# Gated groups, accumulating y transfers and unused products in the two norms of a two-layer block

## The chip, the cores and the metric

One core of a Trainium2 chip runs the whole program. Times are device microseconds of an execution; every kernel runs several times and the median counts. All data are float32 except a few bfloat16 constants.

## What is computed

Two layers follow each other on a stream `x` of 8 batches of 512 rows with 128 channels. Each layer normalises the stream, and adds an attention and a routed feed-forward (FFN) of the normalised rows. The change touches layer 0 and the norms. The part of the reference that matters:

```python
xn = _layernorm(x, axis=-1)
x = x + _L0_attn_ref(xn, ...) + _L0_ffn_ref(xn, ...)
xn = _layernorm(x, axis=-1)
x = x + _L1_attn_ref(xn, ...) + _L1_ffn_ref(xn, ...)

def _L0_ffn_ref(x, router_w, router_b, expert_w, expert_b):
    logits = jnp.einsum('bsd,ed->bse', x, router_w) + router_b
    probs = jax.nn.softmax(logits, axis=-1)
    weights = jnp.max(probs, axis=-1)               # the gate
    top1 = jnp.argmax(probs, axis=-1)
    y_all = jnp.einsum('bsd,eod->bseo', x, expert_w) + expert_b
    y = jnp.take_along_axis(y_all, top1[:, :, None, None], axis=2)[:, :, 0, :]
    return y * weights[:, :, None]
```

## The kernel before

The code is written per engine: each of the five has one list of instructions, and semaphores order them. `x_all` holds the stream on chip, 32 row tiles of 128 rows by 128 channels, four to a batch. `xr_all` holds the normalised row tiles, each with two more columns: a gate (in layer 0 the constant 1) and the row's number. `xnT_all` holds the normalised batches transposed.

**The norms** (`norm_dve`, `norm_act`, `norm0_pe`, `norm1_pe`). VectorE makes statistics for a pair of batches (L519, then six small instructions, L524 to L529), ScalarE the square root (L609), VectorE the reciprocal and the scaled mean (L536, L538, `finished`). Then the row tiles are normalised, on VectorE (L548) or on ScalarE (L617); `ACT_ROWS` says for which batches ScalarE does it. TensorE transposes them into PSUM (L582), ScalarE copies the result to `xnT_all` (L623), and TensorE makes the router's logits of the batch, products with 8 columns (L588). In norm 1 VectorE first adds the layer 0 FFN's result to the stream: `gate * y + x` (L509), with y loaded by SP into two buffers (`y0_loads`, L1176). At the very start of the program TensorE makes 28 products that nobody uses (`unused_products`, L361) while it has nothing else.

**Layer 0.** `routing_dve` finds the expert and the slot of each row. POOL scatters the row tiles, one indirect transfer for each, into `sorted0` in HBM, where the rows of one expert lie together (L759). Meanwhile TensorE, ScalarE and VectorE make the attention's features. The stages of `states` then take the attention batch by batch, up to three in flight (`three`, `two`, `one`), and weave in ten groups of four sorted tiles (`mid`, `behind`). For a group SP loads the sorted rows and, once the result of the group two before is out (`g_yr`), four experts' weights (L837). TensorE transposes and multiplies (L847, L856), VectorE copies the row numbers (L881) and adds the expert's bias (L886), and POOL scatters the four result tiles to their rows in `ydram` (L904), each an indirect transfer. POOL also adds the attention's result to the stream, once a batch (L1148). A stage's queue on POOL is: group `mid`, addition, group `behind`.

**Between the layers.** When POOL's last result tile has landed and the last addition is done, SP issues the y loads. POOL sets up buffers of layer 1 (`attn1_init`, L1256 to L1270), and TensorE, ScalarE and VectorE wait for the end of that (`c_init`) behind norm 1. SP loads `w1`, 2 MB, behind the y loads (L1998). Layer 1 begins with the projections of batch 0 (L1308), which ScalarE takes out of PSUM (L1504, L1510), and with the routing, for which ScalarE makes the exponentials (L737) and VectorE their sums (L683). At the end of the kernel POOL adds the FFN results of layer 1 to the stream by accumulating transfers, 16 of 256 KB (L1976).

Of the kernel before, what the change touches and what calls it, by code (L numbers as in the profile page):

```python
# [22 lines left out]
P = 128  # L23
# [32 lines left out]
def build(nc, d, out, sorted0, sorted1, ydram):  # L56
# [24 lines left out]
    with ctx:  # L81
# [8 lines left out]
        xr_all = sb("xr_all", [P, NT, ROW])  # L90
# [210 lines left out]
        def setup_pool(g):  # L301
# [17 lines left out]
            ch.after(g.memset(xr_all[:, :, C:C + 1], 1.0))  # L319
            ch.after(g.iota(xr_all[:, :, C + 1:C + 2].bitcast(I32), pattern=[[P, NT], [0, 1]], base=0,  # L320
# [159 lines left out]
        start_views(8200)  # L480
        yl = [view(T * C).rearrange("p (t c) -> p t c", t=T) for _ in range(2)]
        s_yl = [sem(f"s_yl{r}") for r in range(2)]
        s_yu = sem("s_yu")
# [7 lines left out]
        ACT_ROWS = [(1, 3, 5), (0, 1, 2, 3, 4, 5, 6)]  # L491
# [7 lines left out]
        def norm_dve(v, layer):  # L499

            def statistics(i):
                ch = Chain(v, s_chain)
                tiles = [i * 2 * T + t for t in range(2 * T)]
                if layer:
                    for t, n in enumerate(tiles):
                        if t % T == 0:
                            v.wait_ge(s_yl[t // T], 16 * (i + 1))
                        xt = flat(x_all, n)
                        ch.after(v.scalar_tensor_tensor(out=xt, in0=yl[t // T][:, t % T, :],  # L509
                                                        scalar=gate[:, 0, n:n + 1], in1=xt,  # L510
                                                        op0=ALU.mult, op1=ALU.add))
# [29 lines left out]
            def rows(i):  # L541
                v.wait_ge(s_rdy, NP2 * layer + i + 1)
                for b in (2 * i, 2 * i + 1):
                    if b in ACT_ROWS[layer]:
                        continue
                    for t in range(T):
                        n = b * T + t
                        ins = v.tensor_scalar(xr_all[:, n, 0:C], flat(x_all, n), rstd[:, n:n + 1], mean[:, n:n + 1],  # L548
                                              ALU.mult, ALU.add)
# [9 lines left out]
            for i in range(1, NP2):  # L559
                statistics(i)  # L560
                if not layer:
# [1548 lines left out]
```

## Time and profile before

| | us |
|---|---|
| median of three runs | 626.19 (625.04 to 631.46) |
| the profiled execution | 626.99 |
| its span, first to last instruction | 623.6 |

| engine | busy in the span, us |
|---|---|
| TensorE (PE) | 500.5 (80%) |
| VectorE (DVE) | 399.9 (64%) |
| ScalarE (ACT) | 295.1 (47%) |
| GpSimd (POOL) | 275.5 (44%) |

The profile is of one execution, in microseconds from the first instruction. PEld is TensorE's loading of weights. The granted clock is a share of 2.4 GHz: it is 1.00 (2.4 GHz) or 0.50 (1.2 GHz) at any moment, and a stretch shows the mean. An engine's idle time counts only where something waits for that engine, so the shares above say little by themselves; the stages have different limits.

### The profile page before, as it was taken

Reading aid. Unit: us, or ns where it says so; the run is one execution under the profiler, and the core shown is the slowest. Engines: PE = TensorE matmul, PEld = TensorE weight load, DVE = VectorE, ACT = ScalarE, POOL = GpSimd, SP = SyncE. Lnnn points to the kernel's source line nnn. Section 1 sums busy time; section 2 is a strip of 40 time slices with the busy share of each in tenths; the row PEclk is TensorE's granted clock in tenths of the full one; section 3 lists DMA queues with packets and bytes.
Section 4 is the critical chain, followed back from the end, with each engine's and each line's share of the span. In section 5 each row is a group of like instructions: output and inputs, shape, how many; then the busy total and the mean of one; then the engine's idle time right before and its main releaser. Section 6 shows DMA issues by size and latency. Waiting matters only on the chain.

```text
span 623.6 us, 19786 instructions
## 1 busy us (share of the span) xinstructions
PE 500.5 (80%) x7185; PEld 414.8 (67%) x7188; DVE 399.9 (64%) x1073; ACT 295.1 (47%) x754; POOL 275.5 (44%) x331
## 2 busy tenths in 40 slices
PE   7795947888603972878888999999899999998975
PEld 3773736787603841555656888898789788977744
DVE  6748876878629358958677275637474756465772
ACT  2523752535504550433435657475756665654420
POOL 7434474468885000776773133232323231423770
PEclk9667978999955566778889899999999999999977
DMA  9999412545413300111113434333325342521795
GB/s 246 186 276 186 90 48 64 152 140 167 145 44 113 124 3 0 53 54 45 55 53 110 140 119 152 94 117 122 126 87 168 96 154 69 166 85 36 88 180 142
DMA packets 80236, 70.10 MB, mean 112 GB/s; under 512 B 7604, under 2 KB 65779, under 8 KB 80142
## 3 DMA queue, kind: packets, MB, share of 16 engines
q1 hardware_dynamic: 62528, 50.87, 30.3%
q0 software_dynamic: 15072, 16.90, 11.9%
q10 hardware_dynamic: 2542, 1.08, 0.7%
q8 instruction: 59, 0.97, 0.7%
q14 instruction: 35, 0.29, 0.2%
HBM read 22.73 MB, written 23.22 MB: 74 GB/s over the span
## 4 chain that ended last, share of the span: by engine, by line
PE 59%; DVE 22%; issue 7%; ACT 6%; DMA 2%; SPq 2%; POOL 1%; DVEq 1%; ACTq 0%; POOLq 0%
PE psum L1887 9%; PE psum L1876 9%; PE psum L1374 4%; PE psum L1308 3%; PE psum L1419 3%; PE psum L1429 3%; PE psum L588 2%; PE psum L1397 2%; PE psum L919 2%; PE psum L1389 2%; PE psum L1044 2%; PE psum L582 2%; PE psum L1290 2%; PE psum L1404 2%; PE psum L1301 2%
## 5 line engine op out<-in xcount | busy, mean ns | idle before, releaser
L1949 POOL DMA_INDIRECT ydram<-xnT_all,f_id x71 | 69.3, 976 | 175.5 <-DVE f_id L1922 116.5
L759 POOL DMA_INDIRECT sorted<-xr_all,slot x96 | 96.2, 1002 | 49.1 <-issue 26.5
L1907 ACT ACTIVATE xr_all<-psum,b1T 128x128 f32<-128x128 f32 x284 | 81.3, 372 | 29.5 <-PE psum L1876 27.6
L1887 PE MATMUL psum<-w,xr_all 128*128 x568 | 76.9, 278 | 3.8 <-DVE xnT_all L1930 3.4
L1876 PE MATMUL psum<-xr_all 128*128 128x128 f32 x568 | 76.9, 279 | 0.0
L1887 PEld LDWEIGHTS psum<-w,xr_all 128*128 128x128 f32 x568 | 69.0, 192 | 5.7 <-issue 5.6
L1930 DVE TENSOR_TENSOR xnT_all<-psum,b_bc 128x128 f32<-128x128 f32 x71 | 20.7, 292 | 81.0 <-PE psum L1887 75.9
L1876 PEld LDWEIGHTS psum<-xr_all 128*128 128x128 f32 x568 | 70.1, 194 | 3.1 <-issue 2.7
L1578 ACT ACTIVATE arena<-arena 128x512 f32<-128x512 f32 x32 | 20.2, 630 | 65.8 <-DVE arena L1665 65.8
L904 POOL DMA_INDIRECT ydram<-xnT_all,arena x40 | 40.8, 1020 | 20.9 <-DVE xnT_all L886 10.3
L582 PE MATMUL psum<-ident,xr_all 128*128 128x128 f32 x64 | 15.6, 394 | 31.4 <-ACT xr_all L617 26.4
L1397 PE MATMUL psum<-arena 128*128 128x128 f32 (+3 forms) x64 | 23.7, 495 | 15.3 <-DVE arena L1645 10.0
L582 PEld LDWEIGHTS psum<-ident,xr_all 128*128 128x128 f32 x64 | 11.6, 218 | 32.8 <-issue 25.8
L1374 PE MATMUL psum<-arena,mix 32*32 32x256 f32 x1024 | 29.4, 424 | 0.1
L1419 PE MATMUL psum<-arena 128*32 128x36 f32 x2048 | 25.4, 205 | 4.2 <-issue 4.0
L1419 PEld LDWEIGHTS psum<-arena 128*32 128x32 f32 x2048 | 22.0, 113 | 10.1 <-issue 8.8
L1389 PE MATMUL psum<-ident,arena 128*128 128x128 f32 x128 | 22.1, 307 | 6.6 <-ACT arena L1578 2.6
L1397 PEld LDWEIGHTS psum<-arena 128*128 128x128 f32 x64 | 11.4, 224 | 24.0 <-issue 16.3
L1583 ACT ACTIVATE arena<-arena 128x128 f32<-128x128 f32 (+3 forms) x32 | 15.1, 472 | 25.7 <-DVE arena L1677 25.7
L588 PEld LDWEIGHTS psum<-rwT,xnT_all 128*128 128x128 f32 x128 | 26.6, 308 | 0.4 <-ACT rwT L393 0.4
L1518 ACT ACTIVATE arena<-psum 32x512 f32<-32x512 f32 x32 | 20.0, 626 | 13.8 <-PE psum L1290 13.6
L1659 DVE COPY_PREDICATED psum<-later,psum 128x512 f32<-128x512 int32 x32 | 22.2, 693 | 6.3 <-PE psum L1374 5.8
(285 smaller groups left out, 1165.7 us busy)
## 6 DMA issues: line engine op xcount, KB each, us to landing
xr_all<-arena SPq DMA_DIRECT2D x71, 256.0 KB
arena<-mix SPq DMA_DIRECT2D x40, 128.0 KB
sorted<-pre_row SPq DMA_DIRECT2D x1, 4680.0 KB, 33.2
xnT_all<-sorted SPq DMA_DIRECT2D x18, 260.0 KB, 3.2
x_all<-ydram POOLq DMA_DIRECT2D x16, 256.0 KB, 9.7
sorted<-pre_row SPq DMA_DIRECT2D x1, 2600.0 KB, 22.3
arena<-sorted SPq DMA_DIRECT2D x10, 260.0 KB
x_all<-in_L_attn_x_dram SPq DMA_DIRECT2D x8, 256.0 KB, 6.4
```

The costliest lines, as they stand in the source:

```text
L582: mm = pe.transpose(psum[:, b % 2, t * P:(t + 1) * P], xr_all[:, b * T + t, 0:C], ident[:, :])
L588: mm = pe.matmul(psum[:, 2, b * (T * E) + t * E:b * (T * E) + (t + 1) * E], xnT(b, t * P, (t + 1) * P), rwT[:, layer, :], start=True, stop ...
L759: g.indirect_dma_start(out=dst, out_offset=bass.IndirectOffsetOnAxis(ap=slot[:, choice, t:t + 1], axis=0), in_=xr_all[:, t, :], in_offset= ...
L904: g.indirect_dma_start(out=ydram, out_offset=bass.IndirectOffsetOnAxis(ap=g_id[n % GID][:, j:j + 1], axis=0), in_=g_y[n % GY][:, j, :], in ...
L1374: mm = pe.matmul(psum[W * k:W * k + W, g, tt * 256:(tt + 1) * 256], c_q[b % 2][row, n * W:(n + 1) * W], c_kz[b % 2][row, :, n * W:n * W + W2],
L1389: mm = pe.transpose(o[:, g * P:(g + 1) * P], c_p[t % 2][:, g * P:(g + 1) * P], ident[:, :])
L1397: pe.matmul(o[:, 0:n], c_gq[b % 2][:, t * P:(t + 1) * P], c_gk[b % 2].rearrange("p n h -> p (n h)")[:, 0:n], start=True, stop=True).then_i ...
L1419: pe.matmul(o[W * k:W * k + W, at_:at_ + HE], part[t % 2][:, g * P + k * W:g * P + (k + 1) * W], c_v[b % 2][:, n + c, g, :, :].rearrange(" ...
L1876: mm = pe.matmul(psum[:, 1 + rr % 2, j * P:(j + 1) * P], f_w1[rr % 4][:, j * P:(j + 1) * P], f_xT[rr % 2], start=True, stop=True)
L1887: mm = pe.matmul(psum[:, 3, 0:C], f_hT[n % 3][:, j * P:(j + 1) * P], w2[:, bass.ds(e * FC + j, 1), :].rearrange("p a f -> p (a f)"), start ...
L1907: ins = act.activation(f_hT[n % 3][:, j * P:(j + 1) * P], psum[:, 1 + rr % 2, j * P:(j + 1) * P], ACT.Relu, bias=b1T[:, bass.ds(e * FC + j ...
L1949: g.indirect_dma_start(out=ydram, out_offset=bass.IndirectOffsetOnAxis(ap=f_id[rr][:, 1:2], axis=0), in_=f_y[rr % 4], in_offset=None, boun ...
```

## The change

- Layer 0's gates travel with the rows: `xr_all` gets a column in front for the constant 1, POOL copies the gates into their column before the first scatter, and each group copies the gates of its rows out (`g_gt`) and multiplies its result by them, after the bias (`group_results`). `g_yr` is raised by the multiplication.
- `y0_loads` on SP goes. POOL issues, ahead of `attn1_init`, eight transfers that add y straight to the stream (`y0_added`), one for each batch with a semaphore of its own. The multiply-adds of norm 1 go. `w1` waits for the third last of these transfers.
- In norm 1 VectorE finishes a pair behind the statistics of the next, and normalises batches 3 and 5 itself.
- `unused_halves`: products with 256 columns that nobody uses, five before a batch's transposes in both norms, and eight at the start; eight more `unused_products` at the start, and 28 in norm 1 once the first y has landed.

```diff
-        xr_all = sb("xr_all", [P, NT, ROW])
+        xr_all = sb("xr_all", [P, NT, 1 + ROW])
...
+        def unused_halves(pe, n):
+            for _ in range(n):
+                pe.matmul(psum[:, 2, 256:512], onesb[:, 0:P], onesb[:, 0:256], start=True, stop=True,
+                          skip_group_check=True)
...
             unused_products(pe, 28)
             pe.wait_ge(s_const, 2)
+            unused_products(pe, 8)
             norm_transposes(pe, 0, 0)
             norm_transposes(pe, 0, 1)
+            unused_halves(pe, 8)
             pe.wait_ge(s_w, 16 * N_W)
...
-        ACT_ROWS = [(1, 3, 5), (0, 1, 2, 3, 4, 5, 6)]
+        ACT_ROWS = [(1, 3, 5), (0, 1, 2, 4, 6)]
...
             def statistics(i):
                 ch = Chain(v, s_chain)
                 tiles = [i * 2 * T + t for t in range(2 * T)]
-                if layer:
-                    for t, n in enumerate(tiles):
-                        if t % T == 0:
-                            v.wait_ge(s_yl[t // T], 16 * (i + 1))
-                        xt = flat(x_all, n)
-                        ch.after(v.scalar_tensor_tensor(out=xt, in0=yl[t // T][:, t % T, :],
-                                                        scalar=gate[:, 0, n:n + 1], in1=xt,
-                                                        op0=ALU.mult, op1=ALU.add))
-                    ch.sync()
-                    v.sem_inc(s_yu, 2)
-                    if i:
-                        finished(i - 1, ch)
                 for t, n in enumerate(tiles):
-                    if not layer and t % T == 0:
-                        v.wait_ge(s_x[n // T], 16)
+                    if t % T == 0:
+                        v.wait_ge((s_yl if layer else s_x)[n // T], 16)
                     ch.after(v.bn_stats(flat(st_all, n), flat(x_all, n)))
                 ch.sync()
+                if layer and i:
+                    finished(i - 1, ch)
...
                 statistics(i)
-                if not layer:
+                if layer:
+                    rows(i - 1)
+                else:
                     finish_and_rows(i - 1)
...
                 norm_logits(pe, 0, b)
                 if b + 2 < B:
+                    unused_halves(pe, 5)
                     norm_transposes(pe, 0, b + 2)
...
             for b in range(1, B):
+                if b + 1 < B:
+                    unused_halves(pe, 5)
                 norm_transposes(pe, 1, b)
                 norm_logits(pe, 1, b - 1)
...
-            if layer and not choice:
-                g.tensor_copy(xr_all[:, :, C:C + 1], gate[:, 0, :].unsqueeze(2)).then_inc(s_ids, 1)
-                g.wait_ge(s_ids, 1)
+            if not choice:
+                g.tensor_copy(xr_all[:, :, 1 + C:2 + C], gate[:, 0, :].unsqueeze(2)).then_inc(s_ids, 1)
+                g.wait_ge(s_ids, layer + 1)
...
+            v.tensor_copy(g_gt[n % GID].unsqueeze(2), g_x[r][:, :, C:C + 1]).then_inc(g_gtr, 1)
...
             v.tensor_tensor(g_y[n % GY], psum[:, 3, :].rearrange("p (j c) -> p j c", j=4), g_w[n % 2][:, :, 1, :],
-                            ALU.add).then_inc(g_yr, 1)
+                            ALU.add).then_inc(g_sum, 1)
+            v.wait_ge(g_gtr, n + 1)
+            v.wait_ge(g_sum, n + 1)
+            v.tensor_tensor(g_y[n % GY], g_y[n % GY], g_gt[n % GID].unsqueeze(2).to_broadcast([P, 4, C]),
+                            ALU.mult).then_inc(g_yr, 1)
...
-        def y0_loads(sp):
+        def y0_added(g):
             for n in range(NGR - GID, NGR):
-                group_scattered(sp, n)
+                group_scattered(g, n)
+            g.wait_ge(b_xu, 1 + B)
             for b in range(B):
-                if b >= 2:
-                    sp.wait_ge(s_yu, b - 1)
-                sp.dma_start(yl[b % 2], y_v[:, 0, b * T:(b + 1) * T, :]).then_inc(s_yl[b % 2], 16)
+                g.dma_start(x_all[:, b * T:(b + 1) * T, :], y_v[:, 0, b * T:(b + 1) * T, :],
+                            accum_op=ALU.add).then_inc(s_yl[b], 16)
...
-            y0_loads(sp)
+            sp.wait_ge(s_yl[B - 3], 16)
             sp.dma_start(w1, d["L1_ffn_w1"].rearrange("e h f -> h e f")).then_inc(s_w3, 16)
...
             states(g, state_pool)
+            y0_added(g)
             attn1_init(g)
...
             phase_end(pe, 1)
+            pe.wait_ge(s_yl[0], 16)
+            unused_products(pe, 28)
             norm1_pe(pe)
```

## Rows read from the trace of the kernel before

**Rows 1.** Busy time by stretch: length, engines (instructions), granted clock, DMA share, GB/s.

```profile
24.60:36.40 11.80, 11.77 (x57) 11.77 (x58) 2.44 (x11) 3.67 (x5) 0.00 (x0) 0.50 1.16 238
...
103.00:123.00 20.00, 16.28 (x127) 14.21 (x125) 16.52 (x51) 11.02 (x28) 5.52 (x6) 1.00 0.43 129
...
195.00:219.60 24.60, 20.65 (x96) 19.90 (x96) 12.92 (x65) 14.83 (x38) 1.13 (x6) 0.50 0.40 127
```

**Rows 2.** Timeline of POOL in the states: start, duration, line, operation, idle before and releaser.

```profile
138.95 0.99 POOL L904 DMA_INDIRECT ydram<-xnT_all,arena  x1 [3.78 <-DVE xnT_all L886]
...
157.30 0.99 POOL L904 DMA_INDIRECT ydram<-xnT_all,arena  x1 [0.17 <-issue]
...
179.92 1.11 POOL L1148 TENSOR_TENSOR x_all<-x_all,arena 128x512 f32<-128x512 f32 x1
```

**Rows 3.** Chain of waits, in order of time: start, length, what.

```profile
181.10 2.79 DMA arena<-ydram
...
216.32 3.23 PE psum L588 x16
```

**Rows 4.** Timelines of ScalarE and VectorE: row tiles of the norms.

```profile
194.13 3.19 ACT L617 ACTIVATE xr_all<-x_all,mean,rstd 128x128 f32<-128x128 f32 x8 [3.59 <-DVE mean L538]
199.48 3.19 ACT L617 ACTIVATE xr_all<-x_all,mean,rstd 128x128 f32<-128x128 f32 x8 [0.35 <-DVE mean L538]
211.07 1.64 ACT L617 ACTIVATE xr_all<-x_all,mean,rstd 128x128 f32<-128x128 f32 x4
...
15.80 2.38 DVE L548 TENSOR_SCALAR xr_all<-x_all,rstd,mean 128x128 f32<-128x128 f32 x4
209.14 1.12 DVE L548 TENSOR_SCALAR xr_all<-x_all,rstd,mean 128x128 f32<-128x128 f32 x4
```

**Rows 5.** Timeline of VectorE in the states: a group's numbers and a group's sum.

```profile
118.99 0.17 DVE L881 COPY arena<-arena 128x4 int32<-128x4 int32 x1
...
155.19 0.69 DVE L886 TENSOR_TENSOR xnT_all<-psum,arena 128x512 f32<-128x512 f32 x1
```

**Rows 6.** Line 1976, accumulating transfers: all, then those in flight from 587 us.

```profile
L1976 POOL DMA_DIRECT2D x_all<-ydram x16: 1294/4348/6099, 580.9 to 598.4; - x16
...
DMA to landing us min/median/max: 4.4/9.7/13.9
```

```profile
L1976 POOL DMA_DIRECT2D x_all<-ydram x5: 1857/2959/4067, 585.9 to 588.9; - x5
...
DMA to landing us min/median/max: 5.4/7.6/8.9
```

**Rows 7.** Timeline of POOL: the last instruction of layer 1's setup.

```profile
196.18 0.24 POOL L1270 COPY arena<-gm 128x32 f32<-128x32 f32 x1
```

**Rows 8.** Timelines at the start of layer 1.

```profile
220.15 2.04 PE L1308 MATMUL psum<-xnT_all,wq 128*128 128x512 f32 x2 [0.61 <-DVEq L229]
...
223.93 2.42 ACT L1510 ACTIVATE arena<-psum,head_m 128x512 f32<-128x512 f32 x4 [1.03 <-PE psum L1308]
...
231.16 0.42 DVE L683 TENSOR_REDUCE den<-ex 128x32 f32<-128x256 f32 x1 [4.11 <-ACT ex L737]
```

**Rows 9.** Timelines of TensorE in the norms (PEld: weight loads).

```profile
1.54 9.07 PE L361 MATMUL psum<-onesb 128*128 128x512 bf16 x28 [1.54 <-POOL onesb L305]
...
7.43 2.69 PEld L361 LDWEIGHTS psum<-onesb 128*128 128x128 bf16 x13 [0.21 <-issue]
...
12.39 1.09 PE L582 MATMUL psum<-ident,xr_all 128*128 128x128 f32 x8 [1.77 <-DVE xr_all L548]
...
18.58 0.64 PE L582 MATMUL psum<-ident,xr_all 128*128 128x128 f32 x4
19.05 0.96 PE L588 MATMUL psum<-rwT,xnT_all 128*128 128x8 f32 x8
...
24.63 1.11 PE L582 MATMUL psum<-ident,xr_all 128*128 128x128 f32 x4 [3.19 <-DVE xr_all L548]
...
207.88 1.71 PE L588 MATMUL psum<-rwT,xnT_all 128*128 128x8 f32 x8
```

More of the change, by code:

```diff
@@ L318, in setup_pool @@
             ch.after(g.memset(rout[:, :, :], 0.0))
-            ch.after(g.memset(xr_all[:, :, C:C + 1], 1.0))
-            ch.after(g.iota(xr_all[:, :, C + 1:C + 2].bitcast(I32), pattern=[[P, NT], [0, 1]], base=0,
+            ch.after(g.memset(xr_all[:, :, 0:1], 1.0))
+            ch.after(g.iota(xr_all[:, :, C + 2:C + 3].bitcast(I32), pattern=[[P, NT], [0, 1]], base=0,
                             channel_multiplier=1))
@@ L478, in two_deep @@
             stage(eng, (B - 1, 0), None)
[L480 to L483, printed above, removed]
+        s_yl = [sem(f"s_yl{b}") for b in range(B)]
         s_rn = sem("s_rn")
@@ L547, in rows @@
                         n = b * T + t
-                        ins = v.tensor_scalar(xr_all[:, n, 0:C], flat(x_all, n), rstd[:, n:n + 1], mean[:, n:n + 1],
+                        ins = v.tensor_scalar(xr_all[:, n, 1:1 + C], flat(x_all, n), rstd[:, n:n + 1], mean[:, n:n + 1],
                                               ALU.mult, ALU.add)
@@ L759, in scatter_pool @@
                 g.indirect_dma_start(out=dst, out_offset=bass.IndirectOffsetOnAxis(ap=slot[:, choice, t:t + 1], axis=0),
-                                     in_=xr_all[:, t, :], in_offset=None, bounds_check=dst.shape[0] - 1,
+                                     in_=xr_all[:, t, 1:1 + ROW], in_offset=None, bounds_check=dst.shape[0] - 1,
                                      oob_is_err=False).then_inc(s_sc, 16)
@@ L798, in build @@
         g_id = [view(4, dt=I32) for _ in range(GID)]
+        g_gt = [view(4) for _ in range(GID)]
         limit[0] = SPACE
@@ L814, in build @@
         g_idr = sem("g_idr")
+        g_gtr = sem("g_gtr")
+        g_sum = sem("g_sum")
         g_wl = [sem(f"g_wl{r}") for r in range(2)]
@@ L830, in group_load @@
                 sp.wait_ge(g_idr, g - 1)
+                sp.wait_ge(g_gtr, g - 1)
             sp.dma_start(g_x[g % 2], sorted0.rearrange("(n p) c -> p n c", p=P)[:, 4 * g:4 * g + 4, :]).then_inc(
@@ L1002, in state_pe @@
                 for k in range(NK):
-                    mm = pe.transpose(psum[:, 2, k * C:(k + 1) * C], a_G[:, k, 0:C], ident[:, :])
+                    mm = pe.transpose(psum[:, 2, k * C:(k + 1) * C], a_G[:, k, 1:1 + C], ident[:, :])
                 mm.then_inc(b_gt, 1)
@@ L1795, in build @@
         f_y = [xnT_all[:, RING * ROW + r * C:RING * ROW + (r + 1) * C] for r in range(4)]
-        assert RING * ROW + 4 * C <= M1 * (W + S) and 7 * F + 2 * P <= NT * ROW
+        assert RING * ROW + 4 * C <= M1 * (W + S) and 7 * F + 2 * P <= NT * (1 + ROW)
         f_id = [sb(f"f_id{r}", [P, 2], I32) for r in range(RING)]
@@ L1958, in ids1 @@
             g.wait_ge(s_sc, 16 * NT * 2)
-            g.iota(xr_all[:, :, C + 1:C + 2].bitcast(I32), pattern=[[P, NT], [0, 1]], base=NT * P,
+            g.iota(xr_all[:, :, C + 2:C + 3].bitcast(I32), pattern=[[P, NT], [0, 1]], base=NT * P,
                    channel_multiplier=1).then_inc(s_ids, 1)
-            g.tensor_copy(xr_all[:, :, C:C + 1], gate[:, 1, :].unsqueeze(2)).then_inc(s_ids, 1)
-            g.wait_ge(s_ids, 3)
+            g.tensor_copy(xr_all[:, :, 1 + C:2 + C], gate[:, 1, :].unsqueeze(2)).then_inc(s_ids, 1)
+            g.wait_ge(s_ids, 4)
         def last_pool(g):
```

6 lines of the change are left out of this document (3 added, 3 removed).

## The prediction

> **What bounds the kernel now.** I read the page first: no engine is full, and the chain that ended last is a mixture of all of them. So I went by stage, with the busy time of each engine in stretches [rows 1], then the timelines of single engines. Four stretches are touched.
>
> Norm 0, to 36.4 us: from 24.6 us on TensorE is busy without a gap (11.77 of 11.80 us), at a granted clock of 0.50, the 1.2 GHz level [rows 1]. It sets the end of the stage; in the 3.19 us before, it waited for a row tile [rows 9].
>
> Layer 0's states, 90 to 181 us: the chain of waits alternates, but from 138.95 us POOL is the engine without slack [rows 2]. It starved once, 3.78 us, for the result of group 3 (L886); from there to 179.92 each indirect transfer costs 0.98 us and 0.30 us of issue, and the additions to the stream (L1148) stand between them. Group 6 starts 157.30, though its result was ready at 155.88 (155.19 + 0.69 [rows 5]): 1.4 us of slack, the smallest behind group 3.
>
> Norm 1, 181 to 219.6 us: the y rows land 2.8 us after issue [rows 3], then VectorE makes multiply-add, statistics, multiply-add, statistics. ScalarE writes the first normalised row tiles at 194.13 [rows 4]. From there TensorE's 1.2 GHz rate and ScalarE's rows, in turn, make 5.8 us for a pair of batches (row tiles of batch 2 start at 199.48, of batch 6 at 211.07), and the last logits end at 219.55 [rows 3, 4]. TensorE was idle for the 23 us before and runs the stage at 0.50 [rows 1].
>
> Start of layer 1: ScalarE waits for the slow Q and K projections, and VectorE waits 4.11 us for ScalarE's exponentials [rows 8].
>
> **The change, part by part.**
>
> *Gates with the rows, layer 0.* POOL copies the gates before the first scatter: 0.24 us, as L1270, a copy of the same shape [rows 7]. The scatters of that stage wait several times for the features that VectorE makes, so the copy disappears there. If that cover were gone: 0.3 us. One more column per row tile changes no count of instructions and 4 bytes of an offset: 0.
>
> *Groups gate their own results.* Each of ten groups gets a 4-element copy (0.17 us, as L881) and a 128x512 multiplication. L886, of the same shape, takes 0.69 us; with the wait for the sum before it I take 0.73 us [rows 5]. SP's weight loads, the next product and POOL's scatter now wait for the second instruction. I followed this along the chain. Group 0's result releases the weights of group 2, +0.73. TensorE's products wait for these weights and pass it on to the next stage, so group 3's sum starts 0.73 late and its gated result is 1.46 late. POOL's starved wait gets longer by that, and everything behind, since POOL is saturated: last addition 179.92 to 181.4. VectorE's own delay grows to about 2.35 us at group 6 (each stage with two groups adds 1.8 us of work, its waits for TensorE take some back). POOL needs that result at 157.30 + 1.46 = 158.76, and it comes at 155.88 + 2.35 = 158.2: it just fits. So +1.5 us at POOL's end. VectorE and POOL can also hold each other up: four row tiles took 2.38 us beside POOL's work and 1.12 us alone [rows 4]. Ten added instructions beside eight of POOL's additions: ends 0 and one such loss, 1.3 us; taken 0.6 us.
>
> *y by accumulating transfers.* POOL itself waits for the last scatters and the last addition, then issues eight, from about 182.6 us (181.10 + 1.5). Transfers of the same kind and size stand at the end of the kernel [rows 6]: the shortest takes 1.29 us to issue and 4.4 us to land. The queue behind it gives the rates: the issues from 585.9 to 588.9 end at 587.8 and 593.0, 1.3 us each; of the same five the first landed at 585.9 + 5.4 = 591.3 and the last at 588.9 + 8.9 = 597.8, so 1.65 us apart. So y0 to y3 land at 187.0, 188.7, 190.5 and 192.2. The statistics need no multiply-add before them. But the first pair is finished only behind the statistics of batch 3: 192.2 + 1.1 (four instructions of a row tile's width), then the reciprocal and the mean, two small ones like L881 with their waits, 0.5 to 0.8 us: ScalarE's first row tiles start at about 194. That is where they start now (194.13): transfer, +1.5 us and the multiply-adds cancel. Batches 4 to 7 land at 194 to 199, ahead of their use.
>
> *Where POOL's issues go next.* The setup of layer 1 (L1256 to L1270) lies behind them: 15.4 us, from the last addition's end, 181.03, to 196.42 [rows 2, 7]. Now it begins at 182.6 + 8 x 1.3 = 193.0 and ends at 208.4. The three engines that need it pass their barrier at about 215: 6.6 us of cover; beyond it each us counts in full.
>
> *w1.* SP loads it once batch 5 has landed, a few us sooner than now, beside y6 and y7, which have over 1 us to spare: 0. If they had none, a delay of theirs would count in full, up to about 2 us.
>
> *Row tiles.* Batches 3 and 5 go from ScalarE (1.64 us for four) to VectorE (1.12 us), which has the room [rows 4].
>
> *Unused products, norm 1.* 28 of them from y0's landing at 187.0. At the kernel's start 28 took 9.07 us, some at 0.43 us, from 7.43 us on at 0.21 (13 weight loads in 2.69) [rows 9]: done at 196, just when the first row tiles are (194.1 + 1.65 = 195.8), and the engine is then at 2.4 GHz. At that level four transposes take 0.64 us instead of 1.11, eight logit products 0.96 instead of 1.71 [rows 9]. Five halves cost 5 x 0.107 = 0.53 us (half the columns of the 28, so half of 0.21). A pair becomes 1.65 (rows) + 0.64 + 0.96 + 0.53 + 0.64 + 0.6 (ScalarE's copy, 128x512 like each of the four L1510 in 2.42 us [rows 8]) = 5.0 to 5.2 us instead of 5.8. From the first row tile on: 4.7 + 5.2 + 5.1, and behind batch 6's tiles 1.65 + 2 x 0.64 + 3 x 0.96 = 5.85 instead of 8.5. That is 20.9 us in place of 25.4: -4.5 us, the last logits at 215.0. At 1.2 GHz the halves cost 5 x 0.213 = 1.07 us per batch and TensorE makes 2 x (1.11 + 1.71 + 1.07) = 7.8 us of a pair.
>
> *Start of layer 1.* If the clock is up at 215, the first projections take half of 2.04 us, and ScalarE's L1510 starts 1.65 us sooner, with all behind it [rows 8]. Behind the exponentials TensorE has idled either way. -1.65 us, or 0.
>
> *Unused products, norm 0.* The eight in front end at 10.6 + 8 x 0.21 = 12.3, before the transposes' 12.39 [rows 9]; the eight halves (0.85 us) come before the wait for the weights, and ScalarE's work between covers what they push (0.4 us if it didn't). Five halves before batches 2 to 4 fall into the wait of 3.19 us before 24.63 [rows 9]. Those before batches 5, 6, 7 lie on the path. If the clock stays at 1.2 GHz as now: 15 x 0.213 = +3.2 us. If it is held at 2.4 GHz: 24.63 + 4 x 0.64 + 5 x 0.96 + 15 x 0.107 = 33.6 instead of 36.4, -2.8 us. I take +3.2: between the last halves (about 23) and 24.63 there is still an idle stretch, in a stage where the engine was granted 0.50 although it was always busy [rows 1]; in norm 1 the 28 products leave no such gap.
>
> **Two rules weighed.** Rows: the shortest accumulating transfer lands after 4.4 us [rows 6]. The Trainium skill, DMA: Bandwidth & Descriptors, in its anatomy of a GpSimd-issued DMA, fits 2.0 us plus the bytes over 436 GB/s: an estimate of 2.6 us for 256 KB, by which the first row tiles would be some 2 us earlier. The trace disagrees, and has a duration for the same thing.
> Rows: The 2.38 us of four row tiles against 1.12 [rows 4] show that VectorE and POOL do hold each other up. The Trainium skill, SBUF — State Buffer, section on SBUF's two separate sides, warns that a VectorE instruction in a two-port mode locks GpSimd out, which then can't write the descriptors of its own DMAs. By it the eight transfers would be late; that is rival C, and its price comes from rows.
>
> **Sum.** Against the profiled execution's own 626.99 us (span 623.6 and 3.4 around it): +3.2 (norm 0) + 0.6 (collisions) + 0 (to the first row tile, +1.5 included) - 4.5 (norm 1) - 1.65 (start of layer 1) = 624.6. That execution is 0.8 above the median of 626.19, so **623.8 us**.
>
> **The rivals.**
> A. *The clock is held in norm 0 too.* For: the halves fill part of the gaps, and from 103 to 123 us the engine kept 2.4 GHz while busy only 16.28 of 20 us [rows 1]. Against: the idle stretch before 24.63. Time: 623.8 - 3.2 - 2.8 = 617.8.
> B. *The clock is lost in norm 1 as well* (the other side). The mechanism: transposes, 8-column products and short waits fill most of a pair, and that very mixture ran at 0.50 for 24 us although TensorE was busy 84% [rows 1]. Once it falls, each half costs 0.213 us on the path. One pair fast (-0.6), two at 7.8 instead of 5.8 (+4.0), the tail as now, nothing at layer 1's start: +3.4 instead of -6.15, so 633.3; it decides from the first pair that runs at 1.2 GHz, and each later pair before the fall takes 2.6 us back (lost after the second: about 630.7).
> C. *The transfers are late.* For: the median issue there is 4.35 us and the median landing 9.7 [rows 6], though with many queued. If they follow each other by 2.4 instead of 1.65 us, y3 lands 2.3 us later: 626.1. Against: VectorE does only single-input statistics then.
> D. *Clock held in norm 0, lost in norm 1*: 623.8 - 5.9 + 7 = about 625 to 627.
>
> **How the numbers follow.** Forecast 0.36, A 0.21, B 0.28 (about two thirds of it above 632.5), C 0.07, D 0.08. The range goes from A less the collisions and 1 us, 616.5, to B, 633.3. A measurement of this kernel can tell about 1% (6.2 us) from no change: below 619.9 lies A with the lower edge of the forecast, 0.24; above 632.5 the worse part of B, 0.20; the rest, 0.56, within.
>
> **What would show it.** Norm 0: granted clock from 24.6 us, and the stage's end (now 36.4) at 39.6 (33.6 in A). States: POOL's last L1148 at 181.4 to 182. Norm 1: first y landing 4.4 us after issue, first row tile at 194.1 plus norm 0's shift, 20.9 us from there to the last logits, the clock over that stretch at 1.00. Layer 1: L1510 starting 1.65 us nearer to the norm's end. It would be wrong if the setup of layer 1 on POOL ends behind the barrier, or if the result of group 6 starves POOL.

## The result and the profile after

| | kernel before | changed kernel |
|---|---|---|
| median of the runs | 628.5 us | 633.8 us |
| ratio, 95% interval | 1 | 1.0069 [1.0041, 1.0097] |
| ratio in a second measurement | 1 | 1.0077 [1.0011, 1.0143] |
| span of the profiled execution | 623.6 us | 636.9 us (second trace 640.4) |

The change costs 0.7%, some 4 to 7 us, where I had 2.4 us of gain; the time is 10 us above the forecast (2.3 of them are the kernel before's own median, 628.5 in place of the 626.2 that the forecast started from) and 0.5 above the range. A ratio is formed from each kernel's runs within 1.5% of its fastest one; some kernels here spread more widely than that, so medians of all runs stand beside the ratios. The two traces lie further apart (636.9 and 623.6 us) than the medians, so a difference between two traces is not yet the change's: below, each is compared with further traces.

Busy time by stretch of the changed kernel (answering to [rows 1]):

```profile
24.60:41.10 16.50, 16.50 (x82) 15.50 (x83) 2.40 (x10) 5.36 (x10) 0.00 (x0) 0.50 1.04 273
...
207.60:220.00 12.40, 8.78 (x75) 7.58 (x76) 11.33 (x47) 9.41 (x24) 11.22 (x17) 1.00 0.82 208
220.00:230.70 10.70, 10.70 (x53) 10.17 (x51) 1.67 (x8) 3.32 (x7) 1.09 (x5) 0.50 0.01 2
```

Norm 0 runs at 0.50 without a gap until 41.1 us (36.3 before). Norm 1 has the clock at 1.00 for its first half and loses it. Timeline of POOL (answering to [rows 2]):

```profile
149.38 0.99 POOL L913 DMA_INDIRECT ydram<-xnT_all,arena  x1 [4.23 <-DVE xnT_all L895]
...
171.02 0.99 POOL L913 DMA_INDIRECT ydram<-xnT_all,arena  x1 [3.90 <-DVE xnT_all L895]
...
193.67 1.11 POOL L1157 TENSOR_TENSOR x_all<-x_all,arena 128x512 f32<-128x512 f32 x1
...
195.51 10.59 POOL L1184 DMA_DIRECT2D x_all<-ydram  x8 [0.72 <-DMA ydram<-xnT_all,arena]
```

L895 is the new multiplication. POOL starves for it twice, for group 3 and for group 6; in the profiled execution of the kernel before it starved once (in five of six further traces with the same states it did twice, see the end of the next section). From one starved scatter to the other it is 21.64 us, where the same stretch took 18.35 [rows 2]. The last addition ends 13.8 us later than before, 6.2 of which were there when the states began (L1053, before L1044, starts at 98.03 instead of 91.84). Chain of waits of norm 1 (answering to [rows 3, 4]):

```profile
197.92 8.20 DMA x_all<-ydram
207.64 3.19 ACT xr_all L617 x8
```

The first row tiles start 12.1 us behind the first issue and 13.5 us later than before. Start of layer 1 (answering to [rows 8]):

```profile
231.31 2.04 PE L1317 MATMUL psum<-xnT_all,wq 128*128 128x512 f32 x2 [0.61 <-DVEq L229]
```

Nothing is won there: the two products take 2.04 us as before [rows 8], the clock is at 0.50 again, and VectorE waits 4.12 us for ScalarE's exponentials (4.11 before).

### The profile page after: what moved, and what is told of

It reads as the page before. It is cut to its first block, busy times and chain, and to the rows that moved or that the text cites. A ratio compares the mean times of both kernels' runs of the same rounds, so it can differ in the third digit from the quotient of the medians.

```text
span 636.9 us, 19990 instructions
## 1 busy us (share of the span) xinstructions
PE 519.8 (82%) x7288; PEld 427.4 (67%) x7292; DVE 403.3 (63%) x1069; ACT 293.1 (46%) x746; POOL 285.5 (45%) x340
## 3 DMA queue, kind: packets, MB, share of 16 engines
q0 software_dynamic: 19296, 19.00, 14.2%
## 4 chain that ended last, share of the span: by engine, by line
PE 59%; DVE 21%; issue 7%; ACT 6%; DMA 3%; POOL 2%; SPq 1%; DVEq 1%; ACTq 0%; POOLq 0%
PE psum L1896 9%; PE psum L1885 8%; PE psum L1383 4%; PE psum L585 3%; PE psum L1438 3%; PE psum L1317 2%; PE psum L1406 2%; PE psum L1053 2%; PE psum L928 2%; PE psum L1428 2%; PE psum L1398 2%; DVE arena L1671 2%; DVE arena L1674 2%; DVE psum L1668 2%; PE psum L579 2%
## 5 line engine op out<-in xcount | busy, mean ns | idle before, releaser
L913 POOL DMA_INDIRECT ydram<-xnT_all,arena x40 | 40.6, 1016 | 25.9 <-DVE xnT_all L895 15.2
L361 PE MATMUL psum<-onesb 128*128 128x512 bf16 x63 | 16.9, 436 | 14.6 <-DMA x_all<-ydram 13.1
L1592 ACT ACTIVATE arena<-arena 128x128 f32<-128x128 f32 (+3 forms) x32 | 15.1, 473 | 26.1 <-DVE arena L1686 26.1
L512 DVE BATCH_NORM_STATS2 st_all<-x_all 128x6 f32<-128x128 f32 x64 | 13.4, 280 | 20.9 <-DMA x_all<-ydram 15.7
L585 PEld LDWEIGHTS psum<-rwT,xnT_all 128*128 128x128 f32 x128 | 24.7, 289 | 1.7 <-ACT rwT L401 1.6
```

The costliest lines, as they stand in the source:

```text
L585: mm = pe.matmul(psum[:, 2, b * (T * E) + t * E:b * (T * E) + (t + 1) * E], xnT(b, t * P, (t + 1) * P), rwT[:, layer, :], start=True, stop ...
L913: g.indirect_dma_start(out=ydram, out_offset=bass.IndirectOffsetOnAxis(ap=g_id[n % GID][:, j:j + 1], axis=0), in_=g_y[n % GY][:, j, :], in ...
```

## The experiments

**Taking the change apart.** "Paths" are the new ways of the gates and y rows.

```
e1 paths alone           changed kernel
                         -unused_products(pe, 8), -unused_halves(pe, 8), -unused_halves(pe, 5)   (norm 0)
                         -wait for s_yl[0], -unused_products(pe, 28), -unused_halves(pe, 5)      (norm 1)
e2 = e1 + norm 1's lines;   e3 = e1 + norm 0's lines
e4 = kernel before + norm 0's lines;   e6 = kernel before + norm 1's lines
e5 = e1 + the 28 products only
```

> The changed kernel without any of the unused matmuls that the change adds (neither norm 0's 8 products, 8 halves and 6 x 5 halves, nor norm 1's 28 products and 6 x 5 halves); the new way of gates and y rows alone stands against the kernel before. Theory 'norm 0': the gating costs POOL about 1.5 us at its end, the transfers make it up, norm 1 runs at 1.2 GHz as before: 0 to +2 us. Rival 'states': in the changed kernel's trace the last addition to the stream ends 13.75 us late, and only 6.2 us of that is there at the end of the feature stage; the other 7.5 us are the gating multiplications' own, group 6's result starving POOL: +5 to +7.5 us. Rival 'clock phase': part of these 7.5 us is norm 0's delay moved against the rise of the clock, so that it is not paid here: +2 to +4 us.

> The changed kernel without norm 0's unused matmuls (8 products, 8 halves, 6 x 5 halves); norm 1 keeps its 28 products and the halves. Against the run without either: theory: from first row tile to last logits 25.4 us becomes 21 to 23.1 (the changed kernel's trace has 23.1, with the clock lost at the third pair of batches), so 2.3 to 4.5 us less than paths alone, and with it about level with the kernel before, -3 to +2 us. Rival 'norm 1 is the loss': the halves at 1.2 GHz and the collision with POOL's memsets eat the gain, and it is 1 us or more slower than paths alone. Norm 0 should show its end at about 36.4 us as before.

> The changed kernel without norm 1's 28 products and halves; norm 0 keeps its unused matmuls. Theory: norm 0's cost comes on top of paths alone, 3.2 us by the three halves' groups on the path, 4.8 by the changed kernel's trace (end of norm 0 at 41.1 instead of 36.3). The slowest of the four. Rival: what norm 0 loses is taken up by slack in the stages behind (the windows of attention before the states), and it is within 1 us of paths alone.

> The kernel before with norm 0's unused matmuls alone added (8 products, 8 halves, 5 halves ahead of each of batches 2 to 7). Theory: granted clock 0.50 through norm 0, end of norm 0 at about 41 instead of 36.4 us, and the whole +3.2 to +6 us, since nothing behind it has slack. Rival 'slack': +0 to +1 us. Rival 'clock held': norm 0 ends at 33.6 us and the whole is 2.8 us faster.

> The changed kernel itself, once more, for a second trace and beside the three others. Its parts gave: paths alone 1.000, with norm 0's unused matmuls 1.018, with norm 1's 1.018, the kernel before with norm 0's 1.016. Theory 'additive': paths + norm 0 + norm 1 = about +3.6%. Rival 'not additive': the 1.007 of the first measurement again; then a part's price hangs on where the later stages fall, not on the part alone. Of its trace: last logits of norm 1 at 230 to 231, as in the first.

> The kernel before with norm 1's unused matmuls alone (28 products from the landing of batch 0's y rows, 5 halves ahead of each of batches 2 to 7). Theory: clock up from about 195, lost again in the stage; first row tile to last logits 21 to 23.5 us instead of 25.4, so layer 1 starts 2 to 4.5 us sooner and the end comes -4.5 to 0 us. Rival 'the later stages give it back': layer 1 starts sooner and the whole is still level or slower (up to +1.8%, as the run with the new paths and norm 1's unused matmuls was), by a longer layer 1.

> The changed kernel with norm 1's 28 products alone: no halves in either norm, no extra products in norm 0. Theory: the clock rises by the 28 and is lost within the first two pairs, since the gaps that the halves fill stay empty; 24 to 25.4 us from first row tile to last logits; the start of layer 1 as late as with the paths alone, +0 to +1.5% against before. Rival: the halves are what costs, and this is the fastest form of norm 1 (21 us).

| run | instructions added to TensorE | ratio to before | medians apart |
|---|---|---|---|
| e1 paths | 0 | 0.9997 [0.9956, 1.0038] | +2.3 us |
| e5 paths, 28 products | 56 | 1.0127 [1.0085, 1.0170] | +6.6 |
| e4 before, norm 0 | 92 | 1.0161 [1.0111, 1.0211] | +8.6 |
| e3 paths, norm 0 | 92 | 1.0176 [1.0134, 1.0218] | +10.8 |
| e6 before, norm 1 | 116 | 1.0217 [1.0166, 1.0267] | +12.3 |
| e2 paths, norm 1 | 116 | 1.0183 [1.0126, 1.0241] | +12.7 |
| changed kernel again | 208 | 1.0077 [1.0011, 1.0143] | +6.8 |

Each half of the unused work alone costs 1.6 to 2.2%, both together 0.7%. That is not additive, and the traces say where the excess lies: in e6 layer 1 starts 6.9 us later than in the kernel before, but ends 14.5 us later. Most of it comes at once, between two products of the same line (L1458) that stand 27.5 us apart in the kernel before (583.65 to 611.16) and 37.6 in e6, 39.1 in e2, 34.7 in e4. The code of layer 1 is the same in all of them. What differs is a wait that nothing in the program causes. e5, with the 28 products only, has such a wait too (3.08 us before a matmul at 592.04).

**Where the blocks of instructions end.** The page of the profile has a queue that loads instructions, here in the changed kernel (59 loads and 0.97 MB in the kernel before):

```profile
q8 instruction: 60, 0.98, 0.7%
```

0.98 MB in 60 loads is 16 KB a load, and 59 or 60 of them for TensorE's 15,333 records make some 256 instructions a load. I counted TensorE's records (matmuls, weight loads, sequencer) in each trace up to every stall of over 1 us that stands before a matmul and ends on "issue", behind 260 us: in the kernel before all five stand at record 190 modulo 256, in e2 at 193, in e6 and the changed kernel at 189. (Weight loads alone also wait on "issue" at other records, such as 1.92 us at 293.89 in the kernel before.) So I take these places for the ends of blocks, which the runs below test. 116 added instructions move them to other matmuls. The Trainium skill (Runtime: NRT & Kernel Launch, Instruction fetch mechanics) states the block, 16 KiB or 256 instructions, and the traces agree; it calls the crossing "mostly hidden", and the runs below differ. The test adds instructions without work:

```
+ for _ in range(58):      # e8, kernel before, behind phase_end(pe, 1), in TensorE's idle time
+     pe.matmul(psum[:, 0, 0:8], onesb[:, 0:P], onesb[:, 0:8], start=True, stop=True)
e9  = e6 + 70 of them (256 instructions in all);    e10 = e4 + 82 of them (256 in all)
e11 = changed kernel + 24 of them (256 in all)
e12 = kernel before + 104 of them (208, as the change);   e15 = e1 + 104 of them
```

> The kernel before with 58 matmuls of 8 columns added in TensorE's idle time between the states and norm 1: as many instructions (116: a weight load and a matmul each) as the unused work of norm 1 adds, with next to no work. What the traces so far show: the instruction queue fetches blocks of 16384 bytes (59 to 60 of them for some 15300 TensorE instructions, so 256 each), and every stall of TensorE put down to 'issue' behind 260 us stands at the same place of a block (records 189 to 193 modulo 256); with 116 instructions more the stalls move to other matmuls (592.74 and 610.65 us: 2.84 and 4.29 us long). Theory 'place of the blocks': with nothing else changed this is +8 to +13 us (about +1.3 to +2.1%), with a stall near 590 and 608 us. Rival 'the unused work itself': within 1 us of before.

> The kernel before with norm 1's unused matmuls (alone +2.2%) and 70 matmuls of 8 columns ahead of them in idle time, so that 256 instructions are added in all and every matmul of layer 1 stands at the same place of its block as in the kernel before. Theory 'place of the blocks': the +2.2% goes; the start of layer 1 at 227 as without them (7 us behind before: VectorE, TensorE, w1 all as there) or earlier, so 0 to +1.1%. By the prediction's own step: -0.7 to -1%. Rival: still +2.2%.

> The kernel before with norm 0's unused matmuls (alone +1.6%) and 82 matmuls of 8 columns in the idle time ahead of norm 1: 256 instructions added in all. Theory 'place of the blocks': what is left is norm 0's own price, 3.2 to 4.7 us, +0.5 to +0.75%. Rival: +1.6% as before.

> The changed kernel with 24 matmuls of 8 columns ahead of its 28 products in idle time: 208 + 48 = 256 instructions added, the place of the blocks in layer 1 as in the kernel before. Theory: the changed kernel's own place is a good one (four stalls behind 260 us, 7.8 us together, against five and 8.0 before), so it stays within 2 us of its +0.7%. Rival: its place costs or brings several us, and the time moves by them.

> The kernel before with 104 matmuls of 8 columns in TensorE's idle time ahead of norm 1: 208 instructions, as many as the change adds, so that layer 1's matmuls stand where they stand in the changed kernel. The changed kernel with 256 added ran at 1.015, with its own 208 at 1.007. Theory 'its own place is a good one': 0.3 to 0.8% faster than the kernel before, 2 to 5 us, and faster than both kernels. Rival 'the place matters only at 92 and 116': within 1 us of the kernel before.

> The new paths alone with 104 matmuls of 8 columns in the idle time: 208 instructions, the changed kernel's own place of the blocks, without any of its unused work. Theory 'its own place is a good one': 2 to 5 us below the run with paths alone, so about -0.4 to 0% against the kernel before. Rival: as paths alone or worse. Together with the changed kernel it gives the price of the unused work at that place: by the theory 4 to 6 us.

| run | added | ratio to before | medians apart |
|---|---|---|---|
| e8 before, 58 small matmuls | 116 | 1.0174 [1.0121, 1.0228] | +10.2 us |
| e9 before, norm 1 | 256 | 0.9996 [0.9944, 1.0048] | +5.3 |
| e10 before, norm 0 | 256 | 1.0042 [1.0006, 1.0078] | +2.6 |
| e11 changed kernel | 256 | 1.0149 [1.0087, 1.0211] | +9.8 |
| e12 before | 208 | 1.0010 [0.9971, 1.0049] | +2.0 |
| e15 paths | 208 | 1.0088 [1.0050, 1.0126] | +3.2 |

e8 settles it: 1.7% with no work added. Timeline of TensorE in e8, the two stalls:

```profile
589.53 0.59 PE L1296 MATMUL psum<-wg,xnT_all 128*32 128x32 f32 x26 [3.93 <-issue]
...
608.23 0.27 PE L1419 MATMUL psum<-arena 128*32 128x36 f32 x1 [5.61 <-issue]
```

The same stretch, from product to product of L1458, in e8 and then in the kernel before (columns as in [rows 1]):

```profile
584.40:625.30 40.90, 27.26 (x565) 21.54 (x560) 19.58 (x42) 9.28 (x19) 18.47 (x15) 0.71 0.98 142
```

```profile
583.70:611.20 27.50, 21.82 (x564) 16.34 (x561) 18.66 (x38) 8.77 (x18) 18.30 (x14) 0.88 1.32 176
```

The same 565 matmuls take 13.4 us more. The two stalls are 9.5 us of idle time, and the granted clock falls from a mean of 0.88 to 0.71, so the matmuls themselves take 5.4 us more (together 15.0; other waits shrink a little). In the kernel before the longest wait on "issue" here is 0.5 us. That the loads are late because POOL's accumulating transfers keep the DMA engines full just then (share 0.98 to 1.32) fits, but wasn't tried. With the place restored, +2.2% becomes 0.0 (e9) and +1.6% becomes +0.4 (e10). e9's runs spread from 622 to 635 us (and one at 808), so its median, +5.3 us, says less than it seems. The changed kernel's own place, 208, alone costs the kernel before 0.1% (e12), so the theory that it is a good place fell. Whether it explains part of the loss is open: with the new paths the same place gives 1.0088 (e15), where the paths alone have 0.9997 and 1.0038 (e1, and e18 below), and 1.0088 is as much as the changed kernel's 1.0069 and 1.0077 at that place. By the medians e15 is only 1 us above e1 and e18. So what the unused work itself costs at that place lies between nothing (by the ratios) and 2 to 4 us (by the medians). e11, at 1.015 with the place of the kernel before, doesn't fit either: its layer 1 starts 12.3 us behind the kernel before and ends 12.8 behind, so in the traces its layer 1 is as long as before, and the delay is that of the early stages. Between e11 and the changed kernel (1.0149 and 1.0077) the intervals overlap, and I leave the 3 us open.

**The gating.** e13 is e1 without the multiplication (part of the computation left out); e16 and e17 keep it and release earlier; e14 is norm 1's unused work on the new paths, realigned; e18 is e1 again.

```
e13 (in e1)                                   e16 (in e1), e17 (in the changed kernel)
  ALU.add).then_inc(g_yr, 1)                  -sp.wait_ge(g_yr, g)        +sp.wait_ge(g_sum, g - 1)
 -v.wait_ge(g_gtr, ..), -v.wait_ge(g_sum, ..) -pe.wait_ge(g_yr, n + 1)    +if n: pe.wait_ge(g_sum, n)
 -v.tensor_tensor(g_y, g_y, g_gt, MULT)       e14 = e2 + 70 small matmuls (256 in all)
```

> The paths alone (no unused matmuls) and the groups' multiplication by the gates left out, with its wait, so that the rows enter the stream without their gates: this part of the computation is missing. Against paths alone, whose last addition to the stream ended at 189.8 us and which had 1.000 (median 631.0 against 628.7 us). Theory 'gating starves POOL': the scatter of group 6 waits at most 1 us, POOL's last addition ends 2 to 4 us sooner than with the gating, and the whole is 1 to 3 us below it. The prediction's own price is 1.5 us. Rival 'not the gating': POOL's end stays within 0.5 us, and the delay of the states in these traces is the clock's.

> The new paths with norm 1's unused matmuls (28 products, halves; alone +1.8% at their own place) and 70 matmuls of 8 columns in the idle time, 256 instructions added in all. Against paths alone: theory 'gain of norm 1 as in the trace': 23.1 us or less from first row tile to last logits instead of 25.4, 1 to 3 us below paths alone. Rival 'no gain': clock lost after the third pair, then the start of layer 1 behind a wait of some 4 us for ScalarE; 0 to +4 us above paths alone (the kernel before with the same work and place had a median 5 us above, with a wide spread).

> The paths alone (no unused matmuls), with SP's weight loads and TensorE's next group product released by the sum (g_sum) and only POOL's scatter by the gated result. The computation is whole. In the trace of paths alone TensorE waits 2.29 us for group weights at 128.6 us, against 1.50 without the gating, and POOL waits 4.23 and 3.90 us for the results of groups 3 and 6 against 0.61 and nothing. Theory 'the chain': most of the 7.8 us at POOL's end goes, POOL's waits for groups 3 and 6 are at most 2 us each, and the whole is 3 to 6 us (0.5 to 1%) below paths alone and faster than the kernel before. Rival 'VectorE's own time': ten multiplications and copies (9 us) in VectorE's order are what is late; within 2 us of paths alone.

> The changed kernel whole, unused matmuls included, with the same earlier release of SP and TensorE. Theory 'the chain': 3 to 6 us below the changed kernel's 633.8, so about level with the kernel before. Rival: no difference from the changed kernel, +0.7 to +1.1%.

> Paths alone, once more, beside the two others: 628 to 632 us, 0 to +0.5% against the kernel before; last addition to the stream about 7 us later than without the gating, whatever the execution.

| run | ratio to before | medians apart |
|---|---|---|
| e13 no gating | 0.9871 [0.9820, 0.9922] | -5.1 us |
| e18 paths again | 1.0038 [1.0002, 1.0075] | +1.8 |
| e16 paths, earlier release | 1.0017 [0.9981, 1.0052] | +0.8 |
| e14 paths, norm 1 | 1.0034 [0.9991, 1.0078] | +6.0 |
| e17 changed, earlier release | 1.0120 [1.0082, 1.0158] | +6.8 |

Timeline of POOL, the first scatters of groups 3 and 6, in e13, in e18 and in e16:

```profile
139.86 0.99 POOL L904 DMA_INDIRECT ydram<-xnT_all,arena  x1 [0.61 <-issue]
...
158.26 0.99 POOL L904 DMA_INDIRECT ydram<-xnT_all,arena  x1 [0.17 <-issue]
```

```profile
143.54 0.99 POOL L908 DMA_INDIRECT ydram<-xnT_all,arena  x1 [4.23 <-DVE xnT_all L890]
...
165.19 0.99 POOL L908 DMA_INDIRECT ydram<-xnT_all,arena  x1 [3.90 <-DVE xnT_all L890]
```

```profile
141.89 0.99 POOL L909 DMA_INDIRECT ydram<-xnT_all,arena  x1 [1.40 <-DVE xnT_all L891]
...
164.20 0.99 POOL L909 DMA_INDIRECT ydram<-xnT_all,arena  x1 [4.22 <-DVE xnT_all L891]
```

Busy time between the two groups, in e13 and in e18 (engines in the order TensorE, its weight loads, VectorE, ScalarE, POOL):

```profile
140.00:158.00 18.00, 15.31 (x126) 14.09 (x125) 15.13 (x49) 8.69 (x21) 14.78 (x14) 1.00 0.57 169
```

```profile
143.50:165.00 21.50, 16.64 (x123) 15.38 (x122) 18.22 (x51) 9.11 (x21) 14.52 (x14) 0.92 0.47 141
```

Gating is worth 1.3 to 1.7% (from 1.000 or 1.004 down to 0.987). In e13 POOL is the engine with no slack, three groups in 18.4 us; in e18 VectorE is: 3.1 us more of its work in a period that grows by 3.3 us. Three multiplications are 2.1 us of it (the four-element copies are in both runs). Another 1.4 us is one operation that takes 1.71 us in e18, where the same line takes 0.29 or 0.30 elsewhere; it overlaps POOL's addition to the stream. (A few small copies are shorter, so the two together are more than 3.1.) VectorE, then POOL, in e18:

```profile
159.75 1.71 DVE L1109 TENSOR_TENSOR arena<-arena,bmask 128x128 f32<-128x128 f32 x1
...
160.17 1.12 POOL L1152 TENSOR_TENSOR x_all<-x_all,arena 128x512 f32<-128x512 f32 x1
```

It stands there, with 1.67 to 1.71 us, in all ten traces that have the gating and the original release, and in none of the other ten. VectorE has next to no wait behind it until group 6's result, so it is 1.4 of the 3.9 us that POOL waits. The earlier release did what its edit says for group 3, whose wait falls from 4.23 to 1.40 us; group 6 waits 4.22 us all the same (at a mean clock of 0.85 from group 3 to group 6, against 0.92 in e18, so this is not the release alone). POOL's last scatter ends at 186.67 instead of 187.86 and 188.81, and the whole gains a median of 1 us, inside the intervals. So the chain through SP and TensorE that my prediction followed is the small part, worth about 1 us of the time, and VectorE's own time is left as the large one. With the unused work the earlier release brings nothing (e17, 1.0120, beside 1.0069 and 1.0077 of the changed kernel; the medians +6.8 and +5.3 to +6.8). e16 is the best form of the paths, level with the kernel before; no version that computes everything was faster than the kernel before.

e14 beside e1 and e18: norm 1's unused work doesn't gain anything on the new paths either.

**The same starvation without the gating.** e13's trace is not what the ungated states usually show. Seven traces have the states of the kernel before; in two of them (kernel before, e4) POOL starves for group 3 only, in the other five (e6, e8, e9, e10, e12) for group 6 as well. POOL in e8, and the busy time from group 3 to group 6:

```profile
160.54 0.99 POOL L904 DMA_INDIRECT ydram<-xnT_all,arena  x1 [3.43 <-DVE xnT_all L886]
```

```profile
139.59:160.54 20.95, 16.96 (x114) 15.58 (x114) 16.12 (x45) 8.47 (x21) 14.30 (x14) 0.84 0.47 145
```

There the clock fell: it is 0.84 in the mean where the profiled execution of the kernel before kept 1.00, TensorE's matmuls take 17.0 us in place of 15.4, and VectorE waits 1.70 us for TensorE and 2.10 for ScalarE. From the first addition to the stream to the last one the states take 66.8 us in e13, 69.6 in those two traces, 70.7 to 71.4 in those five, and 74.4 to 74.5 with the gating. So the gating costs 3 to 5 us against the kernel before, and e13's 7.6 us contain, beside the gating, a trace in which POOL never waited over 1 us behind group 0. How much of e13's 1.3% is the clock's was not separated.

## Why the prediction was wrong, point by point

The steps from the traces of this study; "before" here is every trace in which the states are as in the kernel before.

| step | predicted | measured |
|---|---|---|
| norm 0's end | 39.6 us (+3.2) | 39.4 to 41.1 in 7 traces, mean +3.9; alone +2.6 us [0.4, 4.9] (e10) |
| POOL's end, from the states alone | +1.5, and 0.6 for collisions | +6.0 (mean 188.8 of 6 traces with the paths, 182.8 of 6 without gating); 1.7 of it before the first addition |
| y rows: one issue, landing | 1.3 us, 4.4 us | 10.59 / 8 = 1.3 us, 4.2 us (4.2 to 4.8 in 13 traces) |
| last scatter to first row tile | 14.2 becomes 12.7 | 13.1 to 13.2 (e1, e15, e18), 14.0 in the changed kernel |
| first row tile to last logits | 20.9 us | 23.1 (changed kernel, twice) |
| start of layer 1 | -1.65 | 0 |

**The steps that failed.** The first is *Groups gate their own results*: "it just fits". I let VectorE's delay grow to 2.35 us at group 6 and trusted its waits for TensorE to take back what each stage adds. But between groups 3 and 6 it has 15.1 us of work in 18 without the multiplications (e13), and with them 3.1 more: 2.1 of multiplications and 1.4 beside POOL's addition (small copies gave 0.4 back), where I had taken 0.6 us for such losses in the whole of the states. That leaves hardly a wait to take it from. Group 6's result came 3.9 us late for POOL, and everything behind moved with it. The slack was also read too large. A starved scatter starts 0.84 us behind the end of the result that it waits for (every one of them in every trace); in the kernel before the one at 138.95 waited for this:

```profile
137.42 0.69 DVE L886 TENSOR_TENSOR xnT_all<-psum,arena 128x512 f32<-128x512 f32 x1
```

So the slack of group 6 was 0.6 us, not 1.4, and by my own figures 158.2 + 0.84 was already behind 158.76. I had named this as what would make it wrong. The term was 2.1 us and measured 6.0; 1.7 of these were there at the first addition to the stream, before any gated result was used, and stay unexplained.

The second is *Unused products, norm 1*: "the engine is then at 2.4 GHz" and stays there. It is true for the first 12.4 us of the stage in the changed kernel (clock 1.00); then the clock was lost at 220.0 us, in the third pair, and the halves and logits behind it ran at 0.50. Over the eight traces with this work the stage took 23.1, 23.1, 23.1, 23.9, 25.6, 26.6, 26.6 and 27.6 us, a mean of 24.9. Without it the new paths take 24.9 (e1, e15, e18, e13) and the kernel before 25.4. The six of the eight on the new paths have a mean of 24.2, so 0.7 us are left there; the changed kernel's own two traces have 23.1, so 2.3 of the 4.5 us. Where the clock went early the halves are a pure cost. In e6 it was gone about 2 us into the stage; first that short stretch, then the rest:

```profile
198.87:206.00 7.13, 5.42 (x27) 4.37 (x28) 6.67 (x35) 6.15 (x16) 2.00 (x6) 0.64 0.41 116
206.00:226.40 20.40, 20.40 (x100) 19.26 (x100) 7.04 (x35) 9.55 (x24) 0.00 (x0) 0.50 0.33 114
```

TensorE is busy without a gap and at half its rate. So of -4.5 us next to nothing is left on average, and the -1.65 at the start of layer 1, which hung on it, is 0.

**What held.** Norm 0's clock and price, with one term too small: the halves before batches 2 to 4 were to fall into the wait of 3.19 us, and that wait is now filled to the last (16.50 of 16.50 us), so some of them lie on the path. The y rows: the rate of issue and the landing came from the queue at the kernel's end [rows 6]. (My y0 to y3 should have read 187.0 to 192.0 at 1.65 us apart, not to 192.2.) The estimate of 2.6 us from the Trainium skill (DMA: Bandwidth & Descriptors, the anatomy of a GpSimd-issued DMA) is 1.6 us below the 4.2 us measured. POOL's setup of layer 1 moved behind the issues: its first memset is shown from 201.7, under the last issues, and from their end at 206.1 it took 15.2 us (to 221.3), as before, 9 us ahead of the barrier. It cost VectorE 2.5 us: four row tiles took 3.60 us beside a memset of 2448 columns, where four take 1.1 alone [rows 4].

**The sum.** From -2.4 us against before: +6.2 for the two gains that didn't come, +3.9 for the gating, +0.7 for norm 0 make +8.4; measured are +4.3 and +4.8 by the ratios, +5.3 and +6.8 by the medians. The 2 to 4 us between are not settled; with the 2.3 us that the changed kernel's own two traces kept in norm 1 the sum is +6.1 and lies inside what was measured. The place of the instruction blocks (e15) is in neither sum. Layer 1's length swings from 398 to 407 us among traces with the same code at the same place, so a late start isn't passed on in full, nor by a fixed share. A pure delay ahead of layer 1 (e7, idle copies on ScalarE in the kernel before) was to measure this and has no result.

**The rivals.** B (the clock lost in norm 1) named what happened there and, at 633.3, the time nearest to the result, but that is luck: its stage would take 28.8 us (25.4 + 3.4), the changed kernel's two took 23.1, since the clock fell only in the third pair, and half of the loss is the gating, which B hasn't. A didn't occur in any of the seven traces with norm 0's unused work. C in part: y3 landed 10.6 us behind the first issue where 9.6 were predicted and 11.9 were rival C's; in the other traces with the paths it was 9.4 to 10.6. D needs A's clock in norm 0, so it didn't occur either.

**A reading that misled.** The one execution profiled before had POOL's last scatter end at 179.9 us; four other traces with the same code up to there, e8, e9, e6 and e12, have it at 183.0, 183.5, 184.6 and 184.8. Its states, the part that I took every slack from, were 3 to 5 us quicker than usual. The "1.4 us of slack" at group 6 was a number of that execution: all these four starved there by 3.43 us.

## What to carry to other kernels

Before you add work to an engine in a pipelined stage, add up its busy time over one period between the waits of the engine that sets the pace: 15.1 of 18.0 us with 2.1 to add leaves 0.8, and one operation prolonged by 1.4 us beside POOL took that and more. Take a slack from more than one trace, and subtract the 0.84 us from a result to the transfer that waits for it. Work meant to hold TensorE's clock must be priced at the lower clock first, since it costs twice as much exactly where it fails. And compare variants of a kernel with long unrolled code at the same place of the instruction blocks (fill up to a multiple of 256 instructions in idle time), or a difference of 1 to 2% may be the place alone.

## What the runs showed of the hardware that I had not expected

- TensorE stalls at ends of its 256-instruction blocks, by up to 5.6 us (e8; there among dense small matmuls at a DMA share of 0.98); 116 added instructions cost 1.7%, 208 cost 0.1%, in the same kernel.
- Such a stall can cost more than its own length: with the two in e8 the mean granted clock fell from 0.88 to 0.71, and the same matmuls took 27.3 us in place of 21.8.
- Keeping TensorE busy isn't keeping its clock: in norm 0 it was busy 16.50 of 16.50 us at 0.50, and in all seven traces with this work the mean clock from 24.6 us to the end of the stage was 0.50 or 0.51.
- VectorE beside POOL: an operation of 128x128 took 1.67 us (L1114 at 165.62) in the changed kernel, over POOL's addition at 166.01, and 0.30 at 155.54 beside a transfer's issue. It stands at the same place in all ten traces of that form.
- A transfer on POOL that waits for VectorE's result starts 0.84 us behind that result's end (138.95 against 138.11 in the kernel before; 0.83 to 0.85 in all 20 traces).
